# A transformer layer over graphs on eight cores: the order in which each engine issues its instructions is drawn up anew

## The diff under test

The calls of all four compute engines are put in another order. No call is added or taken away, no function is touched, and the list of the DMA queue stays as it was. The new lists come from a search over orders whose model lets VectorE and GpSimd not use SBUF at the same time. The one call that isn't of a function, the single-column Gelu on ScalarE that stood ahead of the first real Gelu, now stands between two of the last ones.

```diff
--- before.py
+++ after.py
@@ -349,8 +349,8 @@
 
             pool.wait_ge(consts, 3)
             inv_std(0)
+            masks(0)
             weights_lo(Q, slice(1, 2))
-            masks(0)
             inv_std(1)
             weights_lo(V, slice(0, 2))
             masks(1)
@@ -363,35 +363,35 @@
             normalise(1, 0)
             lower_half(2)
             normalise(1, 1)
+            add_out_bias(1)
             inv_std(3)
+            masks(3)
+            normalise(2, 0)
             mlp_lower(0)
-            normalise(2, 0)
+            normalise(2, 1)
+            normalise(3, 0)
+            lower_half(3)
+            normalise(3, 1)
             mlp_lower(1)
-            normalise(2, 1)
-            mlp_lower(2)
-            lower_half(3)
-            normalise(3, 0)
-            normalise(3, 1)
             normalise(4, 0)
             inv_std2(0)
+            mlp_lower(2)
+            normalise(4, 1)
             mlp_lower(3)
-            normalise(4, 1)
-            masks(3)
-            add_out_bias(1)
             normalise(5, 0)
             normalise(5, 1)
             add_out_bias(2)
+            normalise(6, 0)
+            inv_std2(1)
             add_mlp_bias(0)
-            inv_std2(1)
-            normalise(6, 0)
             normalise(6, 1)
             add_mlp_bias(1)
             normalise(7, 0)
-            add_out_bias(3)
+            mlp_lower(4)
             normalise(7, 1)
             inv_std2(2)
+            add_out_bias(3)
             add_mlp_bias(2)
-            mlp_lower(4)
             mlp_lower(5)
             mlp_lower(6)
             mlp_lower(7)
...
@@ -517,24 +517,24 @@
             keys_out(2)
             queries_out(2)
             exps(2, 7, 8)
+            heads_out(0)
+            exps(3, 0, 1)
+            exps(3, 1, 3)
             weights_out(2)
             transposed_out(3)
-            exps(3, 0, 1)
-            heads_out(0)
-            exps(3, 1, 3)
             exps(3, 3, 8)
             exps(4, 0, 6)
             weights_out(3)
             keys_out(3)
             exps(4, 6, 8)
             exps(5, 0, 3)
+            exps(5, 3, 4)
+            exps(5, 4, 5)
             queries_out(3)
-            exps(5, 3, 4)
+            exps(5, 5, 8)
             weights_out(4)
-            exps(5, 4, 5)
             heads_out(1)
             n2_out(0)
-            exps(5, 5, 8)
             exps(6, 0, 1)
             exps(6, 1, 2)
             weights_out(5)
@@ -544,14 +544,13 @@
             n2_out(1)
             exps(7, 0, 7)
             exps(7, 7, 8)
-            nc.scalar.activation(early[:, 1:2], ident[:, 0:1], ACT.Gelu)
+            weights_out(7)
             gelu(0, 0)
             gelu(0, 1)
-            weights_out(7)
+            gelu(0, 2)
             n2_out(2)
+            gelu(0, 3)
             heads_out(3)
-            gelu(0, 2)
-            gelu(0, 3)
             gelu(0, 4)
             gelu(0, 5)
             gelu(0, 6)
@@ -575,6 +574,7 @@
             gelu(2, 7)
             gelu(3, 0)
             gelu(3, 1)
+            nc.scalar.activation(early[:, 1:2], ident[:, 0:1], ACT.Gelu)
             gelu(3, 2)
             gelu(3, 3)
             gelu(3, 4)
...
@@ -732,135 +732,135 @@
             variances(0)
             pair_norm(0)
             weights_lo(K, 0)
+            first_halves()
             weights_lo(K, 1)
-            first_halves()
-            first_lower(0)
             pair_stats(1)
             variances(1)
+            weights_lo(Q, 0)
+            first_lower(0)
             first_lower(1)
-            weights_lo(Q, 0)
             pair_norm(1)
             first_query_out(0)
+            pair_stats(2)
             first_query_out(1)
             upper_half(1)
             scores_out(0, 0)
-            pair_stats(2)
             scores_out(0, 1)
             variances(2)
             reciprocals(0, 0)
+            scores_out(1, 0)
+            mlp_upper(0)
+            scores_out(1, 1)
+            reciprocals(0, 1)
+            pair_stats(3)
             values_out(0)
-            scores_out(1, 0)
-            reciprocals(0, 1)
             pair_norm(2)
             reciprocals(1, 0)
-            scores_out(1, 1)
-            pair_stats(3)
+            values_out(1)
             upper_half(2)
             weights_out(0)
-            values_out(1)
             reciprocals(1, 1)
+            scores_out(2, 0)
+            scores_out(2, 1)
             variances(3)
-            scores_out(2, 0)
-            mlp_upper(0)
-            scores_out(2, 1)
             weights_out(1)
             reciprocals(2, 0)
             scores_out(3, 0)
+            scores_out(3, 1)
             pair_norm(3)
+            reciprocals(2, 1)
+            scores_out(4, 0)
+            upper_half(3)
+            reciprocals(3, 0)
+            weights_out(2)
             mlp_upper(1)
-            mlp_upper(2)
-            reciprocals(2, 1)
-            scores_out(3, 1)
-            upper_half(3)
             values_out(2)
-            reciprocals(3, 0)
-            scores_out(4, 0)
-            weights_out(2)
+            reciprocals(3, 1)
             scores_out(4, 1)
-            reciprocals(3, 1)
+            scores_out(5, 0)
             residual(0)
+            stats_2(0)
             reciprocals(4, 0)
-            stats_2(0)
             stats_2(1)
             variances_2(0)
+            weights_out(3)
+            mlp_upper(2)
+            reciprocals(4, 1)
             mlp_upper(3)
-            weights_out(3)
-            reciprocals(4, 1)
-            scores_out(5, 0)
             scores_out(5, 1)
+            reciprocals(5, 0)
             norm_2(0)
-            reciprocals(5, 0)
             values_out(3)
             scores_out(6, 0)
             weights_out(4)
             split_2(0)
+            residual(1)
             reciprocals(5, 1)
-            residual(1)
+            scores_out(6, 1)
             stats_2(2)
+            reciprocals(6, 0)
             stats_2(3)
+            up_out(0, 0)
             variances_2(1)
-            up_out(0, 0)
             weights_out(5)
-            scores_out(6, 1)
             up_out(0, 1)
-            reciprocals(6, 0)
+            mlp_upper(4)
             up_out(0, 2)
             norm_2(1)
             reciprocals(6, 1)
-            mlp_upper(4)
             scores_out(7, 0)
             scores_out(7, 1)
+            split_2(1)
             up_out(0, 3)
-            split_2(1)
             reciprocals(7, 0)
             weights_out(6)
             residual(2)
+            up_out(1, 0)
             reciprocals(7, 1)
-            up_out(1, 0)
             stats_2(4)
             stats_2(5)
             variances_2(2)
             mlp_upper(5)
             up_out(1, 1)
             split_h(0, 0)
+            up_out(1, 2)
             norm_2(2)
-            up_out(1, 2)
             weights_out(7)
             up_out(1, 3)
             split_h(0, 1)
+            split_h(0, 2)
...
@@ -1083,9 +1083,9 @@
             warm_up(WARM[2])
             project_upper(K, k_ps(0, 0), 0, 0)
             project_upper(K, k_ps(0, 1), 0, 1)
+            project_upper(Q, q_ps(0, 0), 0, 0)
             project_lower(K, k_ps(0, 0), 0, 0)
             project_lower(K, k_ps(0, 1), 0, 1)
-            project_upper(Q, q_ps(0, 0), 0, 0)
             project_lower(Q, q_ps(0, 0), 0, 0)
             project_upper(Q, q_ps(0, 1), 0, 1)
             project_lower(Q, q_ps(0, 1), 0, 1)
@@ -1095,9 +1095,9 @@
             values(0)
             second_keys()
             queries(1)
+            values(1)
             weights_transposed(0, 0)
             transposed(2)
-            values(1)
             weights_transposed(0, 1)
             scores(1)
             weights_transposed(1, 0)
@@ -1105,14 +1105,14 @@
             weights_transposed(1, 1)
             queries(2)
             weighted_values(0)
+            scores(2)
             weights_transposed(2, 0)
             transposed(3)
             values(2)
-            scores(2)
             weights_transposed(2, 1)
             out_projection(0)
+            weights_transposed(3, 0)
             keys(3)
-            weights_transposed(3, 0)
             queries(3)
             weights_transposed(3, 1)
             values(3)
...
@@ -1134,29 +1134,29 @@
             weights_transposed(6, 1)
             out_projection(2)
             up(1, 0)
+            weights_transposed(7, 0)
             up(1, 1)
-            weights_transposed(7, 0)
             up(1, 2)
             weights_transposed(7, 1)
             up(1, 3)
             transposed_2(2)
             weighted_values(3)
             down(0, 0)
-            out_projection(3)
             down(0, 1)
             down(0, 2)
+            out_projection(3)
             up(2, 0)
-            up(2, 1)
             down(0, 3)
             down(0, 4)
-            transposed_2(3)
             down(0, 5)
             down(0, 6)
+            up(2, 1)
+            transposed_2(3)
+            up(2, 2)
             down(0, 7)
```

(28 more changed lines are left out.)

## The program it belongs to

```python
HIDDEN, HEADS, HEAD_DIM, D_FF = 256, 8, 32, 1024    # x: 64 x 128 x 256, adj: 64 x 128 x 128
nx = _layernorm(x, ln1_g, ln1_b)
q = (nx @ Wq + bq).reshape(B, S, HEADS, HEAD_DIM)    # k, v likewise
scores = jnp.einsum('bqhd,bkhd->bhqk', q, k) / np.sqrt(HEAD_DIM)
scores = jnp.where(adj_mask[:, None, :, :], scores, NEG)
attn = jax.nn.softmax(scores, axis=-1)
out = jnp.einsum('bhqk,bkhd->bqhd', attn, v).reshape(B, S, H)
x = x + out @ Wo + bo
nx = _layernorm(x, ln2_g, ln2_b)
return x + jax.nn.gelu(nx @ W1 + b1, approximate=False) @ W2 + b2
```

## Where the time went without the edit

| what | before |
| --- | --- |
| time, median of 3 runs (lowest to highest) | 106.85 us (106.23 to 107.14) |
| span of the profiled execution, slowest core | 104.8 us |
| spans of the eight cores | 103.5 to 104.8 us |
| TensorE busy (matmuls) | 99.2 us, 95% |
| VectorE, ScalarE, GpSimd busy | 76.3, 74.7, 53.4 us |
| first projection starts, last matmul ends | 9.45 us, 102.15 us |
| first up product (pair 0) starts | 46.26 us |
| mean granted TensorE clock of the cores | 0.983 to 1.000 |

### Its profile

The page is one execution under the profiler, slowest core; times in us unless marked ns, Lnnn a source line. Parts: engine busy times, 40 slices in busy tenths (PEclk is TensorE's granted clock), DMA queues, the critical chain, the costliest instruction groups (busy, mean ns, idle before and its releaser), DMA issues.

```text
span 104.8 us, 2790 instructions; the slowest of 8 cores (103.5 to 104.8 us)
## 1 busy us (share of the span) xinstructions
PE 99.2 (95%) x942; PEld 93.7 (89%) x942; DVE 76.3 (73%) x287; ACT 74.7 (71%) x243; POOL 53.4 (51%) x66
## 2 busy tenths in 40 slices
PE   4989999799999999999999999999999999999990
PEld 4947989798988999899899997999999999999990
DVE  0378469989999989999899897998455865302551
ACT  3337449999999997994599935919899859307900
POOL 3125369969969999939784969396200000000000
PEclk9995799999999999999999999999999999999999
DMA  2699998000000000000000000000000202000023
GB/s 56 203 236 270 287 321 283 11 3 0 0 6 0 0 6 3 0 0 9 0 3 0 0 0 6 0 6 0 3 0 0 100 22 85 0 0 0 0 87 119
DMA packets 5060, 5.57 MB, mean 53 GB/s; under 512 B 563, under 2 KB 4790, under 8 KB 5046
## 3 DMA queue, kind: packets, MB, share of 16 engines
q1 hardware_dynamic: 4630, 5.00, 15.8%
q10 hardware_dynamic: 416, 0.39, 1.1%
HBM read 4.34 MB, written 1.05 MB: 51 GB/s over the span
## 4 chain that ended last, share of the span: by engine, by line
PE 75%; POOL 10%; ACT 4%; DMA 3%; DVE 2%; issue 2%; POOLq 0%; DVEq 0%
PE bank L1070 22%; PE bank L1051 22%; PE bank L1009 7%; PE bank L986 6%; PE bank L916 4%; POOL pw L315 3%; PE bank L880 3%; DMA xs<-in_x 3%; POOL nt_lo L298 2%; PE bank L972 2%; POOL rstd L290 2%; PE bank L999 2%; PE bank L1023 2%; ACT nt_sb L425 2%; PE bank L922 2%
## 5 line engine op out<-in xcount | busy, mean ns | idle before, releaser
L456 ACT ACTIVATE pw<-pw,min_z 128x128 f32<-128x128 f32 x64 | 24.9, 398 | 2.7 <-DVE min_z L650 2.7
L721 DVE TENSOR_TENSOR h_lo<-h_sb,h_hi 128x256 fp32r<-128x256 f32 x32 | 15.1, 479 | 12.9 <-ACT h_sb L493 12.9
L315 POOL TENSOR_TENSOR pw<-pw,rinv 128x512 f32<-128x512 f32 x16 | 16.7, 1049 | 4.3 <-DVE rinv L658 4.0
L1070 PE MATMUL bank<-mlp_hi,h_hi 128*128 128x256 f32 x64 | 18.4, 288 | 0.2 <-ACT n_sb L475 0.2
L1051 PE MATMUL bank<-n_hi,mlp_hi 128*128 128x256 f32 x64 | 18.6, 291 | 0.0
L1051 PE MATMUL bank<-n_lo,mlp_hi 128*128 128x256 f32 x64 | 18.1, 283 | 0.0
L1070 PE MATMUL bank<-mlp_lo,h_hi 128*128 128x256 f32 x64 | 18.1, 283 | 0.0
L1051 PE MATMUL bank<-n_hi,mlp_lo 128*128 128x256 f32 x64 | 18.1, 283 | 0.0
L1070 PE MATMUL bank<-mlp_hi,h_lo 128*128 128x256 f32 x64 | 18.1, 283 | 0.0
L650 DVE CUSTOM_DVE_ANT_0 pw<-bank,mask_add 128x128 f32<-128x128 f32 x64 | 14.4, 282 | 0.0
L1070 PEld LDWEIGHTS bank<-mlp_hi,h_hi 128*128 128x128 f32 x64 | 12.3, 192 | 0.5 <-DVE h_lo L721 0.4
(11 more groups left out here) (88 smaller groups left out, 238.4 us busy)
## 6 DMA issues: line engine op xcount, KB each, us to landing
mlp_raw<-in_w SPq DMA_DIRECT2D x2, 1024.0 KB, 10.3
xs<-in_x SPq DMA_DIRECT2D x3, 256.0 KB, 6.6
out<-xs SPq DMA_DIRECT2D x3, 256.0 KB, 2.2
qkv_raw<-in_wk ACTq DMA_DIRECT2D x1, 256.0 KB, 3.7
qkv_raw<-in_wq SPq DMA_DIRECT2D x1, 256.0 KB, 5.2
qkv_raw<-in_wv SPq DMA_DIRECT2D x1, 256.0 KB, 5.3
wo_sb<-in_wo SPq DMA_DIRECT2D x1, 256.0 KB, 7.3
out<-xs SPq DMA_DIRECT2D x2, 128.0 KB, 1.7
```

What stands on the lines that cost most here:

```text
L315: nc.gpsimd.tensor_tensor(pw[:, u, hs, :], pw[:, u, hs, :], rinv[:, u, hs].unsqueeze(2).to_broadcast([P, HPT, S]), ALU.mult).then_inc(p_do ...
L456: nc.scalar.activation(pw[:, u, h, :], pw[:, u, h, :], ACT.Exp, bias=min_z[:, u, h:h + 1], scale=-1.0, accum_out=sums[:, u, h:h + 1]).then ...
L721: nc.vector.tensor_tensor(h_lo[:, n % HB, :], h_sb[:, n % 2, :], h_hi[:, n % HB, :].bitcast(FP32), ALU.subtract).then_inc(h_lo_done, 1)
L1070: mm = nc.tensor.matmul(y_ps(i, j), a[:, n % HB, toks], b[:, f, :], start=(f == 0 and u == 0), stop=(f == FT - 1 and u == 2))
```

## Expected

TensorE was taken to bound the kernel, busy for 99.2 of 104.8 us. Waits won back, 0.8 us, less 0.6 us of new ones gave about 0.2 us gained; forecast no change, 106.7 us, range 105.6 to 107.9.

## Timing with the edit

The edit cost 3.4% of the run time.

The kernel became slower: the ratio of the times is 1.034 (95% interval 1.028 to 1.041). The profiled execution took 109.65 us, against 106.85 us as the median before. The median of all four executions of the changed kernel, 111.62 us, is not used: in one of them the cores of one die ran at 0.82 to 0.84 of the full clock, and in another a core at 0.969 and its neighbours made one die over 1% longer than the other; the ratio leaves these two out.

What follows compares the result with a forecast made beforehand.

Steps and rivals of the forecast that it cites:

- TensorE's waits are 0.8 us in all, so little can be won.: TensorE's two long waits, 0.6 us for GpSimd's weights and 0.2 us for ScalarE's second normalisation: at most 0.8 us winnable.
- VectorE does other work before values_out(0), which costs 0.3 us at 21 us, and three more exponentials ahead of n2_out(0) cost another 0.3 us.: Near 21 us and before the first up product: two new TensorE waits, estimated at 0.3 us each.
- All three other engines are nearly full between 20.2 and 46.5 us.: Two stretches, 12.90 and 13.40 us: VectorE busy for 12.28 and 12.57, ScalarE for 12.57 and 12.73; GpSimd also nearly full.
- The later Gelu table load lands where ScalarE idles 2.97 us: Ahead of n2_out(2): the moved load falls into ScalarE's 2.97 us of idle time; no cost entered in the sum.
- What VectorE loses to GpSimd is hidden.: Pair of normalisations takes 0.73 us alone, 1.33 us beside a GpSimd operation; such VectorE time is hidden while TensorE is full.
- The slower outcome that it allowed for: VectorE behind at 21 us and before the up products: TensorE waits 1.5 us more, 108.3 us; slower by over 1%: 0.23.

## Afterwards

### Why the prediction was wrong

It forecast no change, 106.7 us, and the kernel takes 3.4% longer. **The main cause:** TensorE has hardly a free microsecond, and with the new order the other engines, each of which works through its list strictly in order, hand it its operands or empty its buffers later in three places. On cores with an undisturbed clock (a mean of 0.994 or more) the last matmul ends 2.5 us later: 1.0 us is lost up to the first up product, through small waits for ScalarE, VectorE and GpSimd; 0.5 us from there to the second pair's transposes, and 1.0 us from there to the third's, where VectorE delivers late. With the lists up to the first up product, one swap of TensorE's transposes and the Gelu table load all put back, and the rest of the new order kept, such cores took 104.1 us, against 103.9 us before and 106.4 us changed.

- *TensorE's waits are 0.8 us in all, so little can be won.* Right. The 0.6 us wait for the normalised weights did go: values(1) fills it.
- *VectorE does other work before values_out(0), which costs 0.3 us at 21 us, and three more exponentials ahead of n2_out(0) cost another 0.3 us.* Neither wait came as forecast, and the sum was too small. On core 6, an undisturbed one, TensorE waited only 0.08 us for values_out(0) and not at all for n2_out(0). The exponentials delayed weights_out(4) instead, which now stands behind them on ScalarE: TensorE waited 0.12 us for it, and the stretch from the first pair's second transposes to the first up product grew by 0.28 us. Up to those transposes 0.7 us was lost, not in one wait but in five of about 0.2 us (0.23, 0.18, 0.23, 0.21 and 0.23 us: GpSimd once, VectorE and ScalarE twice each) in place of the one of 0.6 us. The rest is, by estimate, the run-out at each stop: matmuls that follow each other start 0.12 us apart but last 0.28 us, so a stop costs some 0.16 us beside the idle time. With TensorE's old order at the start beside the new lists of the others (and the swap and the load put back) the kernel took 113.55 us: TensorE then waits 1.5 us for values_out. Which calls of the start cost most stays open.
- *All three other engines are nearly full between 20.2 and 46.5 us.* So they were but for GpSimd, which was busy for 10.78 of the first 12.90 us and 11.43 of the other 13.40.
- *The later Gelu table load lands where ScalarE idles 2.97 us,* and so was put at nothing. This is the step that failed worst: it cost 0.86 us between the second pair's transposes and the third's. The idle time was read on ScalarE, ahead of n2_out(2), but what the load delays is on VectorE: it waits for the first Gelu in split_h(0, 0), and up_out(1, 2) and norm_2(2) stand behind that in its list. TensorE then waited 0.7 us for that normalisation. With this one call put back the third pair's transposes started 0.8 us earlier, and the undisturbed cores took 105.7 us instead of 106.4. The Trainium skill, ScalarE: Activation LUTs, section "What ACT_TABLE_LOAD costs", measures about 1283 ns for a load, and about 1380 ns more for a drain. The load here took 1.28 us; with 0.01 us ahead of it and 0.02 us up to the Gelu behind it, no such drain shows.
- *What VectorE loses to GpSimd is hidden.* Not always. Delayed by the load, the split of the first Gelu (L721) fell beside a GpSimd addition and took 1.26 us; with the load put back it began 0.27 us ahead of that addition and took 0.41 us. The Trainium skill, SBUF — State Buffer, section "SBUF: two separate sides", says that a VectorE instruction with two inputs in SBUF and a GpSimd one that reads SBUF shut each other out for a whole instruction. The trace is in keeping with it: the addition ran from 62.17 to 63.46 us, and the split, begun at 62.48, ended at 63.74. The model of the search let VectorE and GpSimd not use SBUF at the same time, and its order still put the two side by side. By estimate the 0.85 us that the split lost is as much as the 0.71 us that TensorE waited, so the late load may cost only because it brings the split beside that addition. The change had also moved the addition, add_out_bias(3), behind inv_std2(2); it was not put back alone, so the two are not parted.
- *Not seen at all:* TensorE's transposes of the second half of graph 5's weights moved behind an up product, so VectorE stood 0.67 us with norm_2(1) behind. Undone alone this moves the undisturbed cores by 0.1 us, since with the late start TensorE then waits for GpSimd's weights there; with the early start it is worth 0.7 us of the stretch up to the second pair's transposes.
- *The slower outcome that it allowed for,* 1.5 us of new waits between 21 us and the first up product, had the right direction, but at most 1.0 us arose up to there and 1.5 us behind it.
- *Part of the 3.4% is the clock.* The undisturbed cores are 2.4% slower. The time is the slowest core's, and in the two executions behind the ratio that was one at a mean clock of 0.984 (107.7 us) and one at 0.969 (109.3 us). The kernel before has such cores too, and at like clocks the change costs about as much: 104.8 us before and 107.5 us after at about 0.98, 107.0 and 107.2 us before and 109.3 and 109.7 us after at about 0.97. So a low clock costs about the same before and after; how often it occurs can't be told from so few executions.

### What to carry to other kernels

Where engines work through lists strictly in order, an idle time of the engine that gets more work isn't the margin: follow who waits for its result, and what stands behind that waiter in its own list. Look at the engine that bounds the kernel first: if it is busy throughout, a new order has tenths to win and whole microseconds to lose. And a list can't be judged alone: with TensorE's old order at the start beside the new lists of the others the kernel took 6.4% longer than before; TensorE's new order in that place took 5.3 us less on undisturbed cores, the two later delays being undone in both.

### What was not expected of the hardware

The granted clock near 10 us sets which core is the slowest: in the profiled execution of the changed kernel the two cores at a mean of 0.984 took 107.5 and 107.7 us, the others 106.1 to 107.0 us. On the slowest, by stretch:

```profile
9.00:10.00 1.00, 1.00 (x9) 1.00 (x9) 1.00 (x6) 1.00 (x4) 0.34 (x1) 0.87 0.98 319
10.00:11.00 1.00, 1.00 (x6) 0.93 (x5) 1.00 (x3) 0.30 (x1) 0.96 (x2) 0.50 1.02 288
11.00:12.00 1.00, 1.00 (x6) 1.00 (x6) 0.41 (x2) 0.00 (x0) 0.76 (x1) 0.50 1.08 316
12.00:13.00 1.00, 1.00 (x7) 1.00 (x7) 0.57 (x2) 0.63 (x2) 0.00 (x0) 0.50 0.93 302
```

The column ahead of the last two is the granted clock: 0.50 is the lower of its two levels, 1.2 GHz, and it lasts about three microseconds, though TensorE is busy throughout (1.00 of each 1.00 us). On a core at 0.969, with the start put back alone, it stood at 0.50 in every microsecond from 9 to 15 us. Over all executions the cores at a mean of 0.978 to 0.988 took 107.5 us after and 104.8 us before, 1.1 and 0.9 us more than the undisturbed; at 0.969 it was 109.5 us.
